# Graph attention on one core: row tiles 2 and 3 scored as a pair by seven products

## The diff under test

Tiles 2 and 3 become a pair of their own (numbered n = -1, the "head"). GpSimd combines its query side ahead of the third block of key sums; products of the head wait for single steps of the sums (`t_step`) and not for a whole block (`t_built`). The blocks of the head stand three weighing chunks apart (in the loop it is four). The buffer `p5`, scratch of the key sums before, is now needed while the last two blocks are built; the third uses the last quarter of row tile 3's `adj` buffer, whose load comes later, and the fourth uses space over `ga` and over `g_hi`, `g_lo`. VectorE adds both corrections of a block before it scales them.

```diff
-    FIRST = 4
+    FIRST = 2
+    LOOPED = 4
+    SUM_STEPS = 15
@@ sync
-            for g in range(GROUPS):
+            for g in range(GROUPS - 1):
                 sp.wait_ge(ht_full, g + 1)
                 load_adj(0, 2 + g // PAIRS, g % PAIRS)
...
+                    if t == 1 and q == 2:
+                        sp.wait_ge(t_built, 3)
+                        load_adj(0, 3, 3)
@@ gpsimd
+                if c < 2:
+                    r1, r2 = p5[:, 0, :], p5[:, 1, :]
+                elif c == 2:
+                    r1, r2 = prob[:, 3, 3 * PAIR:3 * PAIR + BANK], prob[:, 3, 3 * PAIR + BANK:4 * PAIR]
+                else:
+                    r1, r2 = sum_r1[:, :], sum_r2[:, :]
                 pool.wait_ge(ht_lo_done, 2 * c + 2)
+                if c == 2:
+                    combine(-1)
+                    pool.wait_ge(ht_full, GROUPS)
                 if c == PAIRS - 1:
                     pool.wait_ge(v_lo_done, GROUPS)
+                    pool.wait_ge(score_full, PAIRS * FIRST)
...
+            for n in range((TILES - LOOPED) // 2):
+                combine(n)
@@ tensor, products_1_5, products_2_6, product_4
-                if first:
-                    pe.wait_ge(t_built, b + 1)
+                if head:
+                    pe.wait_ge(t_step, SUM_STEPS * b + 9)
...
+                if is_head(i, n):
+                    pe.wait_ge(t_step, SUM_STEPS * b + 14)
...
+                if is_head(i, n):
+                    pe.wait_ge(t_built, b + 1)
@@ tensor, order
-            g_tile(0, 2, ps_g[:, 0, :])
+            g_pair(0, -1)
...
             score_chunk(1, 7)
+            products_1_5(0, -1, 0)
             weigh_values(0, 0, 0)
-            score_chunk(2, 0)
...
-            products_1_5(0, 0, 0)
-            weigh_values(0, 1, 2)
-            score_chunk(3, 6)
-            weigh_values(0, 1, 3)
-            products_2_6(0, 0, 0)
-            weigh_values(0, 1, 4)
-            score_chunk(3, 7)
-            weigh_values(0, 1, 5)
+            g_pair(0, 0)
+            products_2_6(0, -1, 0)
+            weigh_values(0, 0, 1)
+            for b in range(PAIRS - 1):
+                s = 2 + 3 * b
+                products_1_5(0, -1, b + 1)
+                weigh_values(0, s // CH, s % CH)
+                products_3_7(0, -1, b)
+                products_2_6(0, -1, b + 1)
+                weigh_values(0, (s + 1) // CH, (s + 1) % CH)
+                product_4(0, -1, b)
+                weigh_values(0, (s + 2) // CH, (s + 2) % CH)
+            products_1_5(0, 0, 0)
+            weigh_values(0, 1, 3)
+            products_3_7(0, -1, 3)
+            products_2_6(0, 0, 0)
+            weigh_values(0, 1, 4)
+            product_4(0, -1, 3)
+            weigh_values(0, 1, 5)
@@ scalar, order
+            seed_b(0, -1, 0)
+            keep_p5(0, -1, 0)
             high_parts(0, 0, 3)
+            copy_g_pair(0, 0)
+            seed_d(0, -1, 0)
             bias_of(0, 1)
             exp_pair(0, 1, 0)
             high_parts(0, 1, 0)
+            for b in range(1, PAIRS):
+                seed_b(0, -1, b)
+                keep_p5(0, -1, b)
+                exp_pair(0, 1, b)
+                high_parts(0, 1, b)
+                seed_d(0, -1, b)
@@ vector, order (all of scale_pair(2, ...) and scale_pair(3, ...) go)
+            finish_c11(0, -1, 0)
+            for b in range(PAIRS):
+                add_c12(0, -1, b)
+                add_c22(0, -1, b)
+                scale_c12(0, -1, b)
+                if b < PAIRS - 1:
+                    finish_c11(0, -1, b + 1)
+                else:
+                    finish_c11(0, 0, 0)
+                scale_c22(0, -1, b)
+                if b < PAIRS - 1:
+                    low_parts(0, 1, b)
+                    finish_c21(0, -1, b)
+                else:
+                    finish_c21(0, -1, b)
+                    low_parts(0, 2, 0)
+                    low_parts(0, 2, 1)
+                if b == 2:
+                    result(0, 0)
+                    low_parts(0, 1, 3)
```

More of the change, by code:

```diff
@@ L48, in gnn_layer @@
     LEAD = 6
-    FIRST = 4
+    FIRST = 2
+    LOOPED = 4
     PRODUCTS = 7
-    LOOPS = (TILES - FIRST - 4) // UNROLL
+    SUM_STEPS = 15
+    LOOPS = (TILES - LOOPED - 4) // UNROLL
     A11, S3, A12, A22, S1, S2, S4 = range(PRODUCTS)
@@ L84, in gnn_layer @@
         v_hl = sb("v_hl", [P, TILES, 2 * D], F16)
+        with ExitStack() as unused:
+            sum_r2 = unused.enter_context(nc.sbuf_tensor("sum_r2", [P, BANK], F32))
         g_hi = sb("g_hi", [P, 2, DC, P], F16)
@@ L98, in gnn_layer @@
         gf = sb("gf", [P, PRODUCTS, P])
+        with ExitStack() as unused:
+            sum_r1 = unused.enter_context(nc.sbuf_tensor("sum_r1", [P, BANK], F32))
         ga = sb("ga", [P, 2, 2, PRODUCTS, P], F16)
@@ L225, in block_count, with is_head @@
         def block_count(i, n, b):
-            return lin(i, 2 * PAIRS, PAIRS * n + b)
+            return lin(i, 2 * PAIRS, PAIRS * (n + 1) + b)
+        def is_head(i, n):
+            return isinstance(i, int) and 2 * i + n == -1
         @block.sync
@@ L334, in low, with combine @@
                 return nc.gpsimd.tensor_tensor(t_lo[:, c, d, cols], src, t_hi[:, c, d, cols], ALU.subtract)
-            r1 = p5[:, 0, :]
-            r2 = p5[:, 1, :]
+            def combine(n):
+                step = 5 * (n + 1)
+                pool.wait_ge(gf_ready, n + 2)
+                nc.gpsimd.tensor_tensor(gf[:, S1], gf[:, S3], gf[:, A22], ALU.add).then_inc(combined, 1)
+                pool.wait_ge(combined, step + 1)
+                nc.gpsimd.tensor_tensor(gf[:, S2], gf[:, S1], gf[:, A11], ALU.subtract).then_inc(combined, 1)
+                nc.gpsimd.tensor_tensor(gf[:, S3], gf[:, A11], gf[:, S3], ALU.subtract).then_inc(combined, 1)
+                pool.wait_ge(combined, step + 2)
+                nc.gpsimd.tensor_tensor(gf[:, S4], gf[:, A12], gf[:, S2], ALU.subtract).then_inc(combined, 1)
+                pool.wait_ge(combined, step + 4)
+                nc.gpsimd.tensor_copy(ga[:, n % 2, 0], gf[:]).then_inc(combined, 1)
+                pool.wait_ge(combined, step + 5)
+                nc.gpsimd.tensor_tensor(ga[:, n % 2, 1], gf[:], ga[:, n % 2, 0], ALU.subtract).then_inc(ga_ready, 1)
             r3 = b22[:, :]
             for c in range(PAIRS):
-                step = 15 * c
+                if c < 2:
[4 more added lines that the diff above has]
+                    r1, r2 = sum_r1[:, :], sum_r2[:, :]
+                step = SUM_STEPS * c
                 pool.wait_ge(ht_lo_done, 2 * c + 2)
+                if c == 2:
+                    combine(-1)
+                    pool.wait_ge(ht_full, GROUPS)
                 if c == PAIRS - 1:
                     pool.wait_ge(v_lo_done, GROUPS)
+                    pool.wait_ge(score_full, PAIRS * FIRST)
                 if c > 0:
@@ L447, in g_pair @@
             def g_pair(i, n):
+                head = is_head(i, n)
                 if isinstance(i, int) and 2 * i + n == 0:
                     pe.wait_ge(g_lo_done, FIRST)
-                else:
-                    pe.wait_ge(gf_ready, lin(i, 2, n))
-                col = (UNROLL * i + FIRST + 2 * n) * P
+                elif not head:
+                    pe.wait_ge(gf_ready, lin(i, 2, n + 1))
+                col = (UNROLL * i + LOOPED + 2 * n) * P
                 for e in range(DC):
@@ L457, in g_pair @@
                         for k, (m, h) in enumerate(((m_hi, ht_hi), (m_hi, ht_lo), (m_lo, ht_hi))):
-                            last = nc.tensor.matmul(ps_g[:, 1, e * 2 * P:(e + 1) * 2 * P],
+                            last = nc.tensor.matmul(ps_g[:, 1 - head, e * 2 * P:(e + 1) * 2 * P],
                                                     m[:, d, e * P:(e + 1) * P], h[:, d, bass.ds(col, 2 * P)],
@@ L498, in products_1_5 @@
             def products_1_5(i, n, b):
-                first = isinstance(i, int) and 2 * i + n == 0
+                head = is_head(i, n)
                 if b == 0:
-                    pe.wait_ge(ga_ready, lin(i, 2, n + 1))
-                if first and b == 0:
+                    pe.wait_ge(ga_ready, lin(i, 2, n + 2))
+                if head and b == 0:
                     pe.wait_ge(scaled, PAIRS * FIRST - 1)
@@ L507, in products_1_5 @@
                 product(bank_a, n, A11, *keys(b, 0, 0), True).then_inc(p1_full, 1)
-                if first:
-                    pe.wait_ge(t_built, b + 1)
-                if not (first and b == 0):
+                if head:
+                    pe.wait_ge(t_step, SUM_STEPS * b + 9)
+                if head and b == 0:
+                    pe.wait_ge(gf_ready, 1)
+                else:
                     pe.wait_ge(p5_kept, block_count(i, n, b))
@@ L593, in _ @@
             score_chunk(1, 7)
+            products_1_5(0, -1, 0)
             weigh_values(0, 0, 0)
-            score_chunk(2, 0)
-            score_chunk(2, 1)
-            g_tile(0, 3, ps_g[:, 1, :])
+            g_pair(0, 0)
+            products_2_6(0, -1, 0)
```

(47 more changed lines are left out.)

## What the kernel has to compute

```python
def _L0_gnn_ref(H, A, W_Q, W_K, W_V):          # H: 4096 x 256, A: 4096 x 4096, f32
    scale = 1.0 / jnp.sqrt(256)
    HQ = H @ W_Q
    HK = H @ W_K
    scores = jnp.einsum('nd,md->nm', HQ, HK)
    scores = scores * A * scale
    attn = jax.nn.softmax(scores, axis=1)
    return attn @ (H @ W_V)
h = jnp.maximum(_layernorm(x, axis=-1), 0.0)
x = x + _L0_gnn_ref(h, adj, W_Q, W_K, W_V)
```

## The kernel as it stood

| | |
|---|---|
| median of 3 runs | 714.79 us (713.96 to 716.05) |
| the profiled execution's own time | 712.97 us |
| its span | 711.2 us |
| TensorE busy | 688.1 us, 97% |
| VectorE busy | 496.8 us, 70% |
| ScalarE busy | 432.4 us, 61% |
| GpSimd busy | 149.4 us, 21% |
| busy share of the 16 DMA engines, main queue | 93.1% |

### Profiler output for the unedited kernel

The page is one execution under the profiler, slowest core; times in us unless marked ns, Lnnn a source line. Parts: engine busy times, 40 slices in busy tenths (PEclk is TensorE's granted clock), DMA queues, the critical chain, the costliest instruction groups (busy, mean ns, idle before and its releaser), DMA issues. The chain is left out here.

```text
span 711.2 us, 12017 instructions
## 1 busy us (share of the span) xinstructions
PE 688.1 (97%) x3904; PEld 383.4 (54%) x3904; DVE 496.8 (70%) x1008; ACT 432.4 (61%) x665; POOL 149.4 (21%) x157
## 2 busy tenths in 40 slices
PE   4899999999999999999999999999999999999986
PEld 3666545555555555555555555555555555555543
DVE  7967655677776777677776766677776767677752
ACT  6766425755675667655675666656575676556571
POOL 1599980302002030302003030301103030300000
PEclk9999999999999999999999999999999999999998
DMA  8933984889999999999999999989999999998575
GB/s 313 349 107 72 216 196 121 216 209 221 229 214 228 221 228 213 223 221 204 233 223 218 207 222 231 240 213 227 223 216 203 224 216 231 215 223 147 128 148 133
DMA packets 298968, 147.92 MB, mean 208 GB/s; under 512 B 269504, under 2 KB 282560, under 8 KB 298944
## 3 DMA queue, kind: packets, MB, share of 16 engines
q1 hardware_dynamic: 298944, 147.62, 93.1%
HBM read 76.28 MB, written 4.19 MB: 113 GB/s over the span
## 5 line engine op out<-in xcount | busy, mean ns | idle before, releaser
L542 PE MATMUL ps_o<-v_hl,parts_t 128*128 128x512 f16 x1024 | 347.4, 380 | 6.0 <-DMA parts_t<-parts 6.0
L544 PE MATMUL ps_o<-v_hl,parts_t 128*128 128x256 f16 x1024 | 280.0, 273 | 0.0
L1012 DVE TENSOR_TENSOR parts<-prob,parts 128x1024 f16<-128x1024 f32 x128 | 163.1, 1274 | 128.0 <-ACT parts L785 128.0
L542 PEld LDWEIGHTS ps_o<-v_hl,parts_t 128*128 128x128 f16 x1024 | 100.5, 98 | 127.5 <-DMA parts_t<-parts 8.1
L775 ACT ACTIVATE prob<-prob,exp_bias,exp_scale 128x1024 f32<-128x1024 f32 x128 | 158.8, 1240 | 1.1
L785 ACT CAST parts<-prob 128x1024 f16<-128x1024 f32 x128 | 133.9, 1046 | 28.5 <-DMA parts_t<-parts 26.2
L819 ACT COPY ps_s<-ps_s 128x512 f32<-128x512 f32 x56 | 31.9, 570 | 174.4 <-DVE p_max L976 169.7
L976 DVE CUSTOM_DVE_ANT_0 prob<-ps_s,prob,p_max 128x512 f32<-128x512 f32 x154 | 114.9, 747 | 25.2 <-issue 18.8
L544 PEld LDWEIGHTS ps_o<-v_hl,parts_t 128*128 128x128 f16 x1024 | 100.5, 98 | 35.2
L377 POOL TENSOR_TENSOR gf<-gf 128x128 f32<-128x128 f32 x14 | 9.0, 645 | 443.2 <-ACT gf L793 443.2
L483 PE MATMUL ps_s<-ht_hi,ga 128*128 128x512 f16 x168 | 63.7, 379 | 0.3 <-DVE p_max L963 0.3
(11 more groups left out here) (126 smaller groups left out, 815.7 us busy)
## 6 DMA issues: line engine op xcount, KB each, us to landing
prob<-in_adj_dram SPq DMA_DIRECT2D x128, 512.0 KB, 4.7
x_out<-in_x_dram SPq DMA_DIRECT2D x32, 128.0 KB, 4.4
out_dram<-x_out SPq DMA_DIRECT2D x32, 128.0 KB, 4.1
prob<-in_x_dram SPq DMA_DIRECT2D x7, 512.0 KB, 8.2
parts_t<-parts SPq DMA_TRANSPOSE x128, 4.9
prob<-in_x_dram SPq DMA_DIRECT2D x2, 256.0 KB, 2.8
w_in<-in_L_gnn_W_Q_dram SPq DMA_DIRECT2D x1, 256.0 KB, 4.5
w_in<-in_L_gnn_W_K_dram SPq DMA_DIRECT2D x1, 256.0 KB, 5.0
```

Source lines behind the costliest of these rows:

```text
L542: nc.tensor.matmul(ps_o[:, j % 2, :], parts_t[:, q, 0, col, :], v_hl[:, m, :], start=(m == 0), stop=False)
L544: last = nc.tensor.matmul(ps_o[:, j % 2, 0:D], parts_t[:, q, 1, col, :], v_hl[:, m, 0:D], start=False, stop=(m == TILES - 1))
L1012: nc.vector.tensor_tensor(parts[:, q % 2, 1, :], prob[:, j % ABUFS, q * PAIR:(q + 1) * PAIR], parts[:, q % 2, 0, :], ALU.subtract).then_in ...
```

## Expected

TensorE was taken to set the time, with GpSimd's sums now on its path. The sum was -2.9 us of work, +2.7 us of wait and up to a microsecond of waits: 714.4 us, between 711.8 and 717.2.

## Timing with the edit

Change in run time: +0.85%.

The changed kernel takes 718.83 us (median of 8 runs, 717.06 to 721.30), the kernel before 713.99 us in the same comparison; the ratio is 1.0085 with a 95% interval of 1.0064 to 1.0106. It is slower by 5 to 6 us: the medians differ by 4.8 us, and the ratio makes 6.1 us of 714. The profiled executions differ by 4.6 us (717.55 against 712.97 us, spans 715.8 against 711.2 us).

The account below looks back on a forecast made before the run.

Parts of the forecast that it names:

- TensorE has 2.9 us less to do: Tiles 2 and 3: 12 fewer 512-column products save 2.6 us, a vanished scaling wait 0.3 us; TensorE alone ends about 711.9 us.
- GpSimd comes onto the path and ends at about 107 us: Second combination, for tiles 4 and 5: 109.0 us with one more 4.8 us combination in front, estimated 107 us with fewer VectorE meetings.
- TensorE then waits 2.7 us there, and that eats nearly all of the gain: First product of tiles 4 and 5, due about 104.3 us: TensorE waits 2.7 us for GpSimd's second combination, against 2.9 us saved.
- "0 to 1 us" for tile 2's late end: Tile 2 finishes late, so its exponentials, transposes and first weighing stand close behind each other: 0 to 1 us lost.
- The 0.3 us wait of the kernel before: Around the change, TensorE loses 0.3 us to a scaling; the forecast has this loss gone.
- The strongest way to the other side, 717.3 us: GpSimd keeps 20 us per set, combination comes at 109 us, tile 2's first transposed weights 1 us late: about 717.3 us.
- the range: Forecast time of the whole changed kernel: between 711.8 and 717.2 us, around 714.4 us.

## Looking back

### Why the prediction was wrong

**The main cause.** The change put one more combination (the sums of a pair's query side, `ga`) among GpSimd's key sums, and GpSimd was already as late as TensorE could bear: its combination for tiles 4 and 5 ended at 104.2 us in the kernel before and was used at 105.4 us. After the change it ended at 108.1 us, and TensorE was there at 104.8. It stood still for 3.4 us and then ran at 1.2 GHz, the lower of its two clock levels, where it took 3.6 us for work that needs 1.95 us at 2.4 GHz. With the low parts of one block of key sums left out of the changed kernel, so that GpSimd was done 78.1 us after its first sum and not 83.3, the wait and the fall of the clock were gone and the ratio to the kernel before went from 1.0085 to 0.9998. Six idle instructions of one combination's size in the kernel before, with nothing else of the change, made it slower by 1.2% (0.6 to 1.8%).

**TensorE has 2.9 us less to do: right in the count.** Twelve matmuls of 512 columns start 0.216 us apart, and the balance of the two traces up to the second block of tiles 4 and 5 closes within 0.5 us with that term in it.

**GpSimd comes onto the path and ends at about 107 us: right in mechanism, 1.1 us short, and that close by luck.** The prediction took 2 us off the 109.0 us that one more combination would give, as VectorE's low parts would meet GpSimd less often. The sums of the third and fourth block did run faster, by 1.4 us together (39.6 us, 41.0 before), but the combination behind them met a low part and took 6.2 us in place of 4.8; two of its instructions of 0.46 us took 0.90 and 1.44 us. So nothing was left of the 2 us. The end came at 108.1 us and not at 109.0 mostly because GpSimd began its sums 0.7 us earlier in this execution.

**The step that failed: "TensorE then waits 2.7 us there, and that eats nearly all of the gain".** The wait was priced at its own length. It was 3.4 us (GpSimd at 108.1 and not 107, TensorE at 104.8 and not 104.3), and the clock fell behind it and took 1.7 us more by the trace: 5.1 us in place of 2.7. The profile before had places with a lower clock behind idle time (0.91 and 0.92 from 30 to 50 us, 0.85 from 690 to 700, behind a wait of 2.5 us), but not here, and the price was not carried over. The Trainium skill (TensorE: Matmul & The Clock Gate, "What's actually happening") says that the engine's clock is halved by default and that activity releases it. The traces agree in that the clock fell behind idle time: to 1.2 GHz after waits of 3.4 and 4.8 us for `ga`, while the granted clock stayed at 1.00 after waits of 1.7 and 2.1 us at the same product, in the kernel with 14 useless matmuls ahead of it and in the one with 2.6 us of other work moved ahead of it. In time this share of the loss is not shown: the kernel with the useless matmuls kept the clock, but GpSimd ended 3 us later in it, and its ratio of 1.0065 (1.0023 to 1.0106) cannot be told from 1.0085.

**"0 to 1 us" for tile 2's late end: too small.** The first transpose of tile 2 was issued 5.0 us ahead of its weighing, and not 10.6. TensorE waited 2.0 us for transposes between 150 and 165 us. These waits do not hang on the late combination alone: with the low parts of one block left out they were 4.5 us, though TensorE no longer waited for `ga`.

**A term that was missing: 0.8 us at the first product of tiles 2 and 3 as a pair.** It waits for the scaling of tile 1's third quarter. Before, a weighing chunk stood between the scores of tile 1 and the next use of that bank; now the product comes at once. The 0.3 us wait of the kernel before went, and this one came.

**The strongest way to the other side, 717.3 us, named the right place and sized it too small,** for the same reason: it had the combination at 109 us and no clock in it. Its sum is off as well: 711.9 us, 4.7 us of wait (104.3 to 109.0) and 1 us make 717.6 us, which is above the upper end of the range, 717.2. The measured 718.83 us lies above the range.

**What stays open.** Without the late combination the changed kernel was as fast as the kernel before, and not 2.9 us faster. With the low parts of one block of key sums left out, the profiled execution had 4.5 us of waits for transposes; with the loads of `adj` halved as well they were gone, and the ratio was still 1.0007 (0.9982 to 1.0032). Both intervals exclude a gain of 2.9 us (0.4%). One candidate is that the kernels with tiles 2 and 3 as a pair wait in some executions at places where the profiled ones did not; no run isolated that. Another is that GpSimd already holds up the kernel before in some executions: in a kernel that has the same instructions up to there, TensorE waited 3.2 us for `ga`. There only what is saved behind this product counts. By the two traces that is an estimated 1.9 us (11.0 us before from this product to the second block of tiles 4 and 5, and 10.8 us less 1.7 us of clock after), which alone would not use up the gain. Issuing the first transpose of tile 2 in the kernel before only 4.75 us ahead of its weighing made it slower by 0.35% and brought none of the expected waits, so it doesn't settle it either.

### What to carry to other kernels

When a change saves work on the engine that sets the time, first look up how much time in hand the other engines' results have at the points where it will now arrive earlier: here it was 1.2 us. TensorE arrived only 0.6 us earlier (104.8 us, 105.4 before), which GpSimd would have met with its old end at 104.2; the combination of 4.7 us that was put in front could not fit. Price an idle gap on TensorE by its length and by a clock that may fall behind it. A helper engine that is busy nearly without a break from 25 to 104 us is on the path, whatever its 21% share of the whole span says.

### What the runs showed that was not expected

- The clock. A 512-column matmul starts 0.216 us after the last at 2.4 GHz and 0.43 us after it at 1.2 GHz. It was at 1.2 GHz for about 3 us behind waits of 3.2, 3.4 and 4.8 us on TensorE (granted clock 0.57 to 0.68 in the 4 us stretch with the most of it), and the waits of 1.0, 1.7 and 2.1 us for `ga` in other kernels left it at 1.00. The length of the last wait does not decide alone. Near the end of the kernel after, the clock fell behind a wait of 2.0 us (granted clock 0.70 from 704 to 708 us), and near the end of the kernel before behind one of 2.5 us (0.61 from 696 to 700 us), while a wait of 2.6 us at that place left it at 1.00 in the kernel with six idle GpSimd instructions. What decides was not tested. The kernel after, where 512-column matmuls and 256-column ones alternate and the next one starts 0.43 and 0.21 us later:

```profile
705.47 0.49 PE L576 MATMUL ps_o<-v_hl,parts_t 128*128 128x512 f16 x1 [1.95 <-DMA parts_t<-parts]
...
705.97 0.63 PE L576 MATMUL ps_o<-v_hl,parts_t 128*128 128x512 f16 x1
706.40 0.42 PE L578 MATMUL ps_o<-v_hl,parts_t 128*128 128x256 f16 x1
706.61 0.63 PE L576 MATMUL ps_o<-v_hl,parts_t 128*128 128x512 f16 x1
```

- The start of the kernel varies more than the effect that was looked for. With the same TensorE instructions up to that point, the first weighing of the old order came at 71.83, 70.25 and 68.59 us in three profiled executions, and GpSimd's third sum instruction between 27.68 and 28.46 us. An earlier TensorE only meets the same GpSimd: in one execution with the old order it waited 3.2 us for `ga`, which the profile before does not show at all.
- A VectorE low part and a GpSimd instruction stretch each other: in the kernel after, 1.23 us became 1.46 to 2.27 us on VectorE, and single GpSimd instructions took 0.4 to 1.0 us longer.
